# Mask copies of batches 4 to 15 issued by SyncE instead of ScalarE in a cross-attention block

## The chip, the cores and the metric

One NeuronCore of a Trainium2 chip runs the whole block. The metric is the device time of one execution in microseconds (us); lower is better.

## What is computed

The reference is a cross-attention block followed by an MLP, in float32, for 16 batches of 256 query rows and 64 context rows, 128 channels, 16 heads of 8 channels:

```python
xq = layer_norm(x, qn_w, qn_b);  ctx = layer_norm(context, cn_w, cn_b)
q = xq @ q_w;  k, v = split(ctx @ kv_w)
attn = where(xa_mask, -max, q k^T * scale);  attn = softmax(attn)
x = x + (attn v) @ proj_w + proj_b
return x + gelu(layer_norm(x) @ fc1_w + fc1_b) @ fc2_w + fc2_b
```

The mask hides context rows and is per batch; it enters the scores before the softmax.

## The kernel before

Each of the five engines has its own program, and they meet at semaphores. The attention part is a software pipeline over 16 batches, written as steps. `steps` (line 215) runs steps 0 and 1 written out, steps 2 to 9 as two turns of a hardware loop of four, and steps 10 to 14 written out again. In step i TensorE (line 1046) does, in this order: the scores of batch i (`scores`, four groups), the transposes of the row maxima of batch i+1 (`max_transposed`, line 949, matmuls of line 954), and, between and behind those, `scores_for_max` of batch i+2 (line 935, the matmuls shown as `bank<-km,qm`), the transpose and the query projection of batch i+3 (`x_transposed`, `project_q`), the numerator and denominator of batch i-1 (`bank<-pt,vbd`, `bank<-pt,vsel`) and the output projection of batch i-2. After the last step the MLP runs in chunks of four row tiles.

The scores are made twice: once as `scores_for_max`, only for the maximum of each row, and once as `scores`, transposed, for the exponentials. The first one contracts over 128 partitions of the tile `qm`, of which there are four in turn (`qm[b % 4]`). Partitions 0 to 31 hold the high part of the queries in four copies by head group (`qm<-qhl`), and partitions 64 to 127 (`RM` and up) hold the batch's mask times -2^96, once for each of the four head groups (`qm<-maskt`, 256 KB). Both arrive by DMA from other SBUF tiles and raise `qm_loaded[b % 4]`; `scores_for_max` of batch b waits for both at its first group (line 940). The second kind of score reads the query tile `qs[b % 4]`, filled by four copies of 128 KB (`qs<-qhl`), and the mask rows of `qm`.

Who issues these copies before the change:

- SyncE issues the query copies. `slots(b, turn)` (line 271) waits for ScalarE's copy of the queries' high part (`q_high`, line 488, semaphore `qhi_done`), issues `qm<-qhl` (line 277) and two `qs<-qhl` (line 281), waits for the low part (`qlo_done`, VectorE) and issues two more `qs<-qhl`. For batches 4 to 15 these stand in a loop of three turns of four. `key_slots(n)` (line 261) issues four copies of keys, `ks<-khl`, each; `key_slots(2)` and `key_slots(3)` stand between `slots(3, 3)` and `slots(4, 0)`.
- The mask copies of batches 0 to 3 are issued by SyncE (`copy_mask`, line 204, the DMA of line 207), those of batches 4 to 15 by ScalarE, in its step i for batch i+3, right behind `normalise(i + 3)` (line 469), which is two ACTIVATE instructions of line 473. In step 1 the pair stands later, behind the first exponential.

What lets ScalarE overwrite the mask rows of `qm[b % 4]`: ahead of the copy it has waited, in the step before, for all four groups of `scores(b - 4)`, by `t_mm`. A mask copy and a query copy that are in flight together share the core's DMA engines; SyncE's queue is q1 in the profile and ScalarE's is q10. The end of a step on TensorE is a wait for `qlo_done` (line 1081) and the output projection.

Of the kernel before, what the change touches and what calls it, by code (L numbers as in the profile page):

```python
# [35 lines left out]
B, N, M, C = 16, 256, 64, 128  # L36
# [25 lines left out]
def ds(start, size):  # L62
    return bass.ds(start, size)


def xattn_block(nc, x, ctx_in, mask, mask_t, weights, vecs, rows, ident_in, hsel_in, vsel_in,
                rsel_in, ident_m_in, out):
    stack = ExitStack()
    with stack:
# [3 lines left out]
        def sem(name):  # L73
            return stack.enter_context(nc.semaphore(name))
# [102 lines left out]
        t_mm, exp_done, od_mm, rden_done, on_done, pj_mm, x1_done, st2_done = (  # L177
            sem("t_mm"), sem("exp_done"), sem("od_mm"), sem("rden_done"), sem("on_done"), sem("pj_mm"),
            sem("x1_done"), sem("st2_done"))
# [8 lines left out]
        def has(b):  # L188

            return not isinstance(b, int) or 0 <= b < B  # L190
# [9 lines left out]
        def value(eng, v):  # L200

            return v if isinstance(v, int) else eng.snap(v)

        def copy_mask(eng, b, turn):

            at, pair = M * (turn % 2), value(eng, (b - turn % 2) // 2)
            eng.dma_start(
                qm[turn][RM:P, :, :].bitcast(F32),
                maskt[at:at + M, ds(pair, 1), :].bitcast(F32).to_broadcast([M, G, N]))\
                .then_inc(qm_loaded[turn], 16)  # L210
# [33 lines left out]
        @block.sync  # L244
        def _(sp):

            for par in range(2):
                sp.sem_inc(yo_free[par], 16)
            sp.dma_start(ident_m[RM:P, :], ident_m_in).then_inc(ld_i, 16)
            sp.dma_start(cs[:, :, :], ctx_in).then_inc(ld_c, 16)  # L250
            sp.dma_start(xs[:, 0:XC[1], :], x[:, 0:XC[1], :]).then_inc(ld_x[0], 16)
            sp.dma_start(vec[:, :], vecs).then_inc(ld_v, 16)
            sp.dma_start(ident[:, :], ident_in).then_inc(ld_v, 16)
            sp.dma_start(mkw[:, :, :], mask).then_inc(ld_k, 16)
            sp.dma_start(mktw[:, :], mask_t).then_inc(ld_t, 16)
            sp.dma_start(w[:, 0:W1], weights[:, 0:W1]).then_inc(ld_w, 16)
            sp.dma_start(xs[:, XC[1]:XC[2], :], x[:, XC[1]:XC[2], :]).then_inc(ld_x[1], 16)
            sp.dma_start(w[:, W1:WCOLS], weights[:, W1:WCOLS]).then_inc(ld_f, 16)
            sp.dma_start(xs[:, XC[2]:XC[3], :], x[:, XC[2]:XC[3], :]).then_inc(ld_x[2], 16)

            def key_slots(n):


                cols = slice(256 * n, 256 * n + 256)
                for part, done in enumerate((k_hi, k_split)):
                    sp.wait_ge(done, n // 2 + 1)
                    for s in (part, part + 2):
                        sp.dma_start(ks[R * s:R * s + R, :, cols].bitcast(F32), khl[:, part, cols].bitcast(F32))\
                          .then_inc(ks_loaded[n], 16)

            def slots(b, turn):


                for part, done in enumerate((qhi_done, qlo_done)):
                    sp.wait_ge(done, b + 1)
                    if part == 0:
                        sp.dma_start(qm[turn][0:R, :, :].bitcast(F32), qhl[turn % 2][:, 0, :].bitcast(F32))\
                          .then_inc(qm_loaded[turn], 16)
                    for s in range(2):
                        at = R * (2 * part + s)  # L280
                        sp.dma_start(qs[turn][at:at + R, :, :].bitcast(F32), qhl[turn % 2][:, part, :].bitcast(F32))\
                          .then_inc(qs_loaded[turn], 16)


            sp.wait_ge(mask_ready, 1)
            for b in range(2):
                copy_mask(sp, b, b)
            key_slots(0)
            for b in range(2):
                slots(b, b)  # L290
            for b in range(2, 4):
                copy_mask(sp, b, b)
            slots(2, 2)
            key_slots(1)
            slots(3, 3)
            key_slots(2)
            key_slots(3)
            with sp.Fori(0, B // 4 - 1) as t:
                for e in range(4):
                    slots(4 * t + e + 4, e)  # L300

            ov = out.rearrange("b (t p) c -> p (b t) c", p=P)

            def store(j, par):
                first, ready = value(sp, CH * j), value(sp, j + 1)
                sp.wait_ge(y_done, ready)
                sp.dma_start(ov[:, ds(first, CH), :], yo[par][:, :, :]).then_inc(yo_free[par], 16)

            with sp.Fori(0, NCH // 2 - 1) as t:
                store(2 * t, 0)  # L310
                store(2 * t + 1, 1)
            store(NCH - 2, 0)

            for half in range(2):
                sp.wait_ge(y_done, NCH + half)
                t = CH // 2 * half
                sp.dma_start(ov[:, NT - CH + t:NT - CH + t + CH // 2, :], yo[1][:, t:t + CH // 2, :])\
                  .then_inc(yo_free[1], 16)

            sp.wait_ge(yo_free[0], 16 * (NCH // 2) + 16)  # L320
            sp.wait_ge(yo_free[1], 16 * (NCH // 2) + 32)
# [117 lines left out]
        def _(act):  # L439
# [11 lines left out]
            def seeds(turn, at, n):  # L451

                act.wait_ge(var_ready, turn + 1)
                nc.scalar.activation(lnv[:, at:at + n], var[:, at:at + n], ACT.Ln).then_inc(lnv_done, 1)
                act.wait_ge(lnv_done, turn + 1)
                nc.scalar.activation(rseed[:, at:at + n], lnv[:, at:at + n], ACT.Exp, scale=-0.5)\
                    .then_inc(seed_ready, 1)
# [11 lines left out]
            def normalise(b, par):  # L469

                wait(act, xt_tr, b - 1)
                for t in range(TB):
                    last = nc.scalar.activation(  # L473
                        xn[par][:, t, :], xs[:, ds(TB * b + t, 1), :].squeeze(1), ACT.Identity,
                        bias=shift[:, ds(NC + TB * b + t, 1)], scale=rstd[:, ds(NC + TB * b + t, 1)])
                last.then_inc(xn_done, 1)
# [13 lines left out]
            def inverse(b, nd=od):  # L490

                act.wait_ge(od_mm, b + 1)
                if isinstance(b, int) and b >= B - 2:


                    act.wait_ge(on_done, b)
                nc.scalar.activation(lnd[:, :], nd[:, N:2 * N], ACT.Ln).then_inc(ln_done, 1)  # L497
                act.wait_ge(ln_done, b + 1)
                nc.scalar.activation(rden[:, :], lnd[:, :], ACT.Exp, scale=-1.0).then_inc(rden_done, 1)

            def mct_copied(b, turn):
                act.wait_ge(mct_tr, b + 1)
                nc.scalar.activation(qm[turn][RX:RX + H, 0, :], misc[RX:RX + H, 0:N], ACT.Copy)\
                    .then_inc(mct_done, 1)

            def mask_copied(b, turn):

                copy_mask(act, b, turn)

            seeds(0, 0, NC)  # L510
            act.wait_ge(ld_t, 16)
            nc.scalar.activation(maskt[:, :, :], mkt.rearrange("p (b n) -> p b n", n=N), ACT.Copy, scale=-BIG)\
# [46 lines left out]
            def step(i, turn):  # L559
                par = turn % 2  # L560


                early = isinstance(i, int) and i == 0
                late = isinstance(i, int) and i == 1
                if has(i + 3) and not early and not late:
                    normalise(i + 3, 1 - par)
                    mask_copied(i + 3, (turn + 3) % 4)
                if has(i - 2):
                    inverse(i - 2)
                for k in range(4):  # L570
                    if has(i):
                        exps(i, k, par)
                    if k == 0 and has(i + 1):
                        mct_copied(i + 1, (turn + 1) % 4)
                    if k == 0 and late:
                        act.wait_ge(scales_ready, 2)
                        normalise(i + 3, 1 - par)
                        mask_copied(i + 3, (turn + 3) % 4)
                    if k == 1 and has(i + 3):
                        x_copied(i + 3)  # L580
                    if early and k == 2:
                        seeds(2, N0, NS - N0)
                    if k == (2 if early else 3) and has(i + 3):
                        q_high(i + 3, (turn + 3) % 4)
                    if k == 1 and isinstance(i, int) and i == B - 2:
                        seeds(3, 0, NA)

            steps(act, step)

            def h_high(j, par):  # L590
# [640 lines left out]
```

## Time and profile before

| what | us |
|---|---|
| median of 3 runs | 213.64 (213.04 to 214.77) |
| time of the profiled execution | 213.05 |
| its span, first to last instruction | 211.2 |
| granted TensorE clock, mean over the span | 0.976 |

The profile is of one execution. Its rows name an instruction by engine, line and tiles (`out<-in`). SPq and ACTq are the queues in which SyncE and ScalarE issue DMAs; `PE` is TensorE, `DVE` VectorE, `ACT` ScalarE, `POOL` GpSimd. All matmuls but the transposes go through one helper and have line 895, so they are told apart by their tiles. Idle time of TensorE ahead of a matmul is put down to what released it, or to "issue" where the profile has no event for it.

### The profile page before, as it was taken

The numbers are of one execution on the slowest core, as the hardware profiler recorded it, in microseconds if no ns is written. First come the engines' busy times: TensorE is split into PE (matmuls) and PEld (weight loads), VectorE is DVE, ScalarE is ACT, GpSimd is POOL, SyncE is SP. The second block draws the span as 40 slices with busy tenths as digits, with TensorE's granted clock in tenths as the row PEclk, the third lists the DMA queues.
The fourth block names the chain that finished last, engine by engine and source line by source line (L and its number), as shares of the span: only waits on it lengthen the run. The fifth ranks groups of instructions, "written<-read, shape, count | busy, mean of one in ns | idle before, by whom it ended". The sixth has DMA issues, their size and how long they took to land.

```text
span 211.2 us, 4511 instructions
## 1 busy us (share of the span) xinstructions
PE 176.4 (84%) x1500; PEld 145.7 (69%) x1500; DVE 130.4 (62%) x350; ACT 121.2 (57%) x245; POOL 101.3 (48%) x86
## 2 busy tenths in 40 slices
PE   0046796929399999999988879989989999999984
PEld 0033485827288877788866857766679989998884
DVE  5499899854246777887776765857777631432111
ACT  6244487525447777787775664565589663355400
POOL 7410398635436887777884686722013222022200
PEclk9999999975969999999999999999999999999999
DMA  4997499999938656678763671300000110011102
GB/s 123 247 417 177 127 165 184 149 162 158 166 68 174 149 144 131 136 144 174 152 143 74 156 172 56 78 0 3 2 0 0 53 50 32 18 50 53 50 25 74
DMA packets 24113, 23.40 MB, mean 111 GB/s; under 512 B 2385, under 2 KB 22993, under 8 KB 23969
## 3 DMA queue, kind: packets, MB, share of 16 engines
q1 hardware_dynamic: 20672, 19.76, 42.5%
q10 hardware_dynamic: 3264, 3.15, 8.2%
q0 software_dynamic: 160, 0.30, 0.8%
q8 instruction: 9, 0.15, 0.3%
q14 instruction: 8, 0.06, 0.1%
HBM read 4.32 MB, written 2.10 MB: 30 GB/s over the span
## 4 chain that ended last, share of the span: by engine, by line
PE 73%; DVE 8%; DMA 7%; issue 5%; ACT 5%; SPq 1%; DVEq 0%; ACTq 0%
PE bank L895 69%; DMA ident<-in_ident 4%; DMA qm<-qhl 3%; PE bank L928 2%; PE bank L1098 2%; PE bank L954 1%; DVE cn L700 1%; ACT xn L473 1%; DVE stats L670 1%; DVE x L748 1%; ACT L605 1%; ACT pt L614 1%; DVE sa L644 0%; ACT ct L460 0%; DVE stats L765 0%
## 5 line engine op out<-in xcount | busy, mean ns | idle before, releaser
L350 POOL TENSOR_TENSOR km<-ks,hsel 32x1024 fp32r<-32x1024 f32 x16 | 30.1, 1885 | 39.2 <-PE bank L895 30.9
L740 DVE TENSOR_REDUCE mc<-bank 128x8 f32<-128x512 f32 x64 | 40.9, 681 | 8.2 <-PE bank L895 8.1
L555 ACT ACTIVATE pt<-bank 128x512 f32<-128x512 f32 x64 | 36.8, 597 | 6.6 <-PE bank L895 6.2
L895 PE MATMUL bank<-km,qm 128*128 128x256 f32 x128 | 28.9, 334 | 12.2 <-issue 8.6
L895 PE MATMUL bank<-qs,kbd 128*128 128x256 f32 x128 | 35.3, 303 | 1.5 <-ACT vraw L535 0.6
L895 PE MATMUL bank<-qm,rsel 128*128 128x256 f32 x128 | 33.5, 288 | 0.0
L614 ACT ACTIVATE pt<-bank,b 128x512 f32<-128x512 f32 x32 | 21.7, 690 | 19.3 <-PE bank L895 19.2
L427 POOL TENSOR_TENSOR cs<-x,row 128x512 f32<-128x512 f32 x8 | 10.3, 1290 | 45.1 <-DVE cn L846 31.7
L895 PEld LDWEIGHTS bank<-w,pt 128*128 128x128 f32 x256 | 29.7, 192 | 1.6 <-issue 1.0
L895 PEld LDWEIGHTS bank<-km,qm 128*128 128x128 f32 x128 | 20.4, 202 | 15.0 <-issue 13.3
L895 PE MATMUL bank<-w,pt 128*128 128x128 f32 x256 | 29.9, 275 | 0.9 <-DVE cn L846 0.9
L358 POOL TENSOR_TENSOR kbd<-ks,hsel 128x1024 fp32r<-128x1024 f32 x16 | 30.2, 1886 | 1.0 <-PE bank L895 1.0
L895 PEld LDWEIGHTS bank<-qs,kbd 128*128 128x128 f32 x128 | 25.1, 196 | 2.8 <-ACT vraw L535 0.8
L895 PE MATMUL bank<-qs,w1hl 128*128 128x512 f32 x96 | 26.3, 409 | 0.8 <-DVE qs L838 0.8
L895 PEld LDWEIGHTS bank<-qm,rsel 128*128 128x128 f32 x128 | 25.2, 197 | 0.0
L895 PEld LDWEIGHTS bank<-qs,w1hl 128*128 128x128 f32 x96 | 16.8, 189 | 4.3 <-DVE qs L838 1.0
L895 PE MATMUL bank<-pt,vbd 128*32 128x256 f32 x256 | 17.6, 393 | 0.4 <-DVE on L759 0.4
L748 DVE TENSOR_TENSOR x<-x,bank 128x256 f32 (+1 forms) x16 | 6.7, 420 | 17.8 <-PE bank L895 17.8
L846 DVE TENSOR_TENSOR cn<-bank,cs 128x512 f32<-128x512 f32 x7 | 4.8, 692 | 20.5 <-PE bank L895 20.5
L895 PE MATMUL bank<-pt,vsel 128*32 128x256 f32 x256 | 16.8, 379 | 0.0
L473 ACT ACTIVATE xn<-xs,shift,rstd 128x128 f32<-128x128 f32 (+1 forms) x32 | 14.1, 493 | 3.4 <-DVE shift L665 2.7
L497 ACT ACTIVATE lnd<-bank 128x256 f32<-128x256 f32 x16 | 6.2, 384 | 17.1 <-PE bank L895 15.1
(93 smaller groups left out, 274.3 us busy)
## 6 DMA issues: line engine op xcount, KB each, us to landing
qs<-qhl SPq DMA_DIRECT2D x64, 128.0 KB, 4.0
qm<-maskt ACTq DMA_DIRECT2D x12, 256.0 KB, 3.9
ks<-khl SPq DMA_DIRECT2D x16, 128.0 KB, 6.4
qm<-qhl SPq DMA_DIRECT2D x16, 128.0 KB, 2.8
out<-cn SPq DMA_DIRECT2D x7, 256.0 KB, 2.3
xs<-in_x SPq DMA_DIRECT2D x2, 512.0 KB, 7.2
xs<-in_x SPq DMA_DIRECT2D x1, 1024.0 KB, 11.0
qm<-maskt SPq DMA_DIRECT2D x4, 256.0 KB, 5.6
```

Of the source, the lines that this page charges most:

```text
L350: nc.gpsimd.tensor_tensor(km[par][0:R, :, :, :], ks[0:R, :, ds(M * b, M)].bitcast(F32).unsqueeze(2).to_broadcast([R, G, HG, M]), hsel[0:R, ...
L358: nc.gpsimd.tensor_tensor(kbd[par][:, :, :, :], ks[:, :, ds(M * b, M)].bitcast(F32).unsqueeze(2).to_broadcast([P, G, HG, M]), hsel[:, :].u ...
L427: nc.gpsimd.tensor_tensor(x1b[par][:, :, :], x1[:, ds(CH * j, CH), :], row[:, 1:2, :].to_broadcast([P, CH, C]), ALU.add).then_inc(x1b_done, 1)
L473: last = nc.scalar.activation(xn[par][:, t, :], xs[:, ds(TB * b + t, 1), :].squeeze(1), ACT.Identity, bias=shift[:, ds(NC + TB * b + t, 1) ...
L497: nc.scalar.activation(lnd[:, :], nd[:, N:2 * N], ACT.Ln).then_inc(ln_done, 1)
L555: nc.scalar.activation(pt[par][:, 2 * k:2 * k + 2, :], t_bank[k % 2][:, :].rearrange("p (j n) -> p j n", j=2), ACT.Exp, scale=SCALE).then_ ...
L614: nc.scalar.activation(gl[par][:, k, :], s_bank[k][:, :], ACT.Gelu, bias=b1[:, k:k + 1])\
L740: nc.vector.tensor_reduce(mc[par][:, t, RX + 8 * half:RX + 8 * half + 8], s_bank[k][:, :].rearrange("p (h m) -> p h m", m=M), AX.X, ALU.ma ...
L748: nc.vector.tensor_tensor(x1[:, ds(TB * b, TB), :], x1[:, ds(TB * b, TB), :], pj[:, 0:N].rearrange("p (t c) -> p t c", t=TB), ALU.subtract ...
L846: nc.vector.tensor_tensor(yo[par][:, :, :], t_bank[par][:, :].rearrange("p (t c) -> p t c", t=CH), x1b[par][:, :, :], ALU.add).then_inc(y_ ...
L895: return nc.tensor.matmul(o, lhsT, rhs, start=start, stop=stop, **kw)
L928: last = nc.tensor.transpose(misc[:, P * t:P * t + P], xn[par][:, t, :], ident[:, :])
```

## The change

SyncE issues the mask copies of batches 4 to 15. The copy of batch b+1 stands behind the query copies of batch b, with a wait of SyncE for `t_mm`, which is the count after the scores of batch b-3. The mask of batch 4 stands between `slots(3, 3)` and the last two groups of key copies. SyncE's loop now has two turns of four batches (4 to 11), and batches 12 to 15 are written out. ScalarE issues no DMA any more.

```diff
             slots(3, 3)
+
+            def next_mask(b, turn):
+
+                sp.wait_ge(t_mm, value(sp, 4 * b - 12))
+                copy_mask(sp, b, turn)
+
+            next_mask(4, 0)
             key_slots(2)
             key_slots(3)
-            with sp.Fori(0, B // 4 - 1) as t:
+            with sp.Fori(0, B // 4 - 2) as t:
                 for e in range(4):
                     slots(4 * t + e + 4, e)
+                    next_mask(4 * t + e + 5, (e + 1) % 4)
+            for b in range(B - 4, B):
+                slots(b, b % 4)
+                if b + 1 < B:
+                    next_mask(b + 1, (b + 1) % 4)
...
-            def mask_copied(b, turn):
-
-                copy_mask(act, b, turn)
...
                 if has(i + 3) and not early and not late:
                     normalise(i + 3, 1 - par)
-                    mask_copied(i + 3, (turn + 3) % 4)
...
                         act.wait_ge(scales_ready, 2)
                         normalise(i + 3, 1 - par)
-                        mask_copied(i + 3, (turn + 3) % 4)
```

## Rows read from the trace of the kernel before

**Rows 1.** The page: shares of the chain that ended last, by engine

```profile
PE 73%; DVE 8%; DMA 7%; issue 5%; ACT 5%; SPq 1%; DVEq 0%; ACTq 0%
```

**Rows 2.** The chain in order of time: start, us, what, attention part

```profile
51.11 6.91 DMA qm<-qhl
...
58.15 1.55 PE bank L895 x8
...
66.20 1.00 PE bank L895 x8
...
104.06 0.99 PE bank L895 x8
...
110.35 1.40 issue
...
118.23 0.57 issue
...
125.29 1.18 issue
...
132.96 4.59 PE bank L895 x52
```

**Rows 3.** Timeline, a loop step: start, us, instruction, idle before it

```profile
94.40 0.55 SPq L277 DMA_DIRECT2D qm<-qhl  x1
...
94.56 0.62 ACTq L207 DMA_DIRECT2D qm<-maskt  x1
...
94.99 3.04 SPq L281 DMA_DIRECT2D qs<-qhl  x4
...
96.03 0.38 ACT L497 ACTIVATE lnd<-bank 128x256 f32<-128x256 f32 x1 [0.89 <-PE bank L895]
...
97.56 0.74 PE L895 MATMUL bank<-km,qm 128*128 128x256 f32 x4
```

**Rows 4.** Timeline, first written-out step (batch 12's queries) and batch 15's copies

```profile
106.69 0.62 ACTq L207 DMA_DIRECT2D qm<-maskt  x1
...
106.97 0.55 SPq L277 DMA_DIRECT2D qm<-qhl  x1
...
130.16 2.57 SPq L281 DMA_DIRECT2D qs<-qhl  x4
```

**Rows 5.** DMA issues at 94.4, 106.9 (two), 121.9, 129.6; last: us to landing

```profile
qm<-qhl SPq DMA_DIRECT2D x1, 128.0 KB, 2.7
...
qm<-maskt ACTq DMA_DIRECT2D x1, 256.0 KB, 4.1
qm<-qhl SPq DMA_DIRECT2D x1, 128.0 KB, 4.7
...
qm<-qhl SPq DMA_DIRECT2D x1, 128.0 KB, 4.5
...
qm<-qhl SPq DMA_DIRECT2D x1, 128.0 KB, 2.8
```

**Rows 6.** DMA queues, windows 108.5:109 and 110:110.5: packets, MB, share of 16 engines

```profile
q10 hardware_dynamic: 85, 0.09, 85.2%
...
q1 hardware_dynamic: 175, 0.16, 96.6%
```

**Rows 7.** Batch 5's mask, issued at 51.85; its queue in 55:56, 56:57

```profile
qm<-maskt ACTq DMA_DIRECT2D x1, 256.0 KB, 8.6
...
q1 hardware_dynamic: 161, 0.15, 112.1%
...
q10 hardware_dynamic: 82, 0.08, 51.0%
```

**Rows 8.** Timeline of SyncE's queue: the last two groups of key copies

```profile
43.85 5.66 SPq L268 DMA_DIRECT2D ks<-khl  x8
```

**Rows 9.** Windows of 1 us, busy time by engine, then PEclk, DMA share, GB/s

```profile
59.00:60.00 1.00, 1.00 (x7) 1.00 (x6) 0.97 (x2) 0.00 (x0) 0.00 (x0) 0.50 0.90 141
```

**Rows 10.** Line 207 on SyncE's queue: landing of its four mask copies

```profile
DMA to landing us min/median/max: 4.6/5.6/6.4
```

## The prediction, made before the changed kernel was run

> **What bounds the kernel now.** I read the page's chain of what ended last first, then the same chain in order of time. TensorE holds 73% of it and DMA with "issue" 12% [rows 1]. In the order of time the reader is to see a regular beat in the middle, and waits at its two ends. From 104.06 to 110.35 us a step takes 6.29 us, and the chain stays on TensorE the whole time: what other engines save there is worth nothing [rows 2]. From 110.35 on, the next three steps take 22.61 us up to 132.96, where three beats would be 18.87. The difference is 3.74 us. Its visible part is the three idle pieces of 1.40, 0.57 and 1.18 us [rows 2], all ahead of the same instruction, the first `scores_for_max` of a batch; the other 0.59 us is the restart, since a matmul that follows a wait can't overlap the one in front.
>
> What are those waits? `scores_for_max` waits for the keys, for a free bank and for `qm`. The timeline of a loop step shows the order of the two copies: SyncE issues batch 10's `qm<-qhl` at 94.40, ScalarE issues batch 11's mask at 94.56, 0.16 us behind it, and TensorE uses the query copy at 97.56 [rows 3]. The copy lands 2.7 us after its issue, at 97.1 [rows 5]: 0.46 us to spare. In the first written-out step the order is turned round. ScalarE issues the mask at 106.69 and SyncE the query copy at 106.97 [rows 4]. Now the query copy takes 4.7 us and lands at 111.67 [rows 5], and TensorE, ready at 110.35, goes on at 111.75 (110.35 + 1.40). Two more steps have that order; the last of them has a landing of 4.5 us. The step after them has no mask at all, its query copy lands in 2.8 us [rows 5], and there is no gap at 132.96 [rows 2]. So a mask issued just behind the query copy costs it nothing, and one issued just ahead costs it 1.2 to 2.0 us.
>
> The queue view says why. In 108.5:109 only ScalarE's queue q10 moves data, at 85% of the engines, and in 110:110.5 it is SyncE's q1 [rows 6]: the copies are served nearly whole and in the order of issue, although they are in two queues.
>
> The other place is batch 4. Its `qm<-qhl` is issued at 51.11 and needs 6.91 us; TensorE goes on at 58.15 [rows 2]. The DMA engines are full there, with the keys' eight copies in front (q1 alone holds them in 55:56) [rows 7].
>
> **The change part by part.**
>
> *The masks leave ScalarE.* Twelve issues of 0.62 us go [rows 3]. ScalarE's next instruction behind such an issue waits 0.89 us for TensorE anyway [rows 3]. I count 0. Bounds: no loss, since only work goes; a gain of 0.1 us a step at most, because steps are TensorE's.
>
> *The masks of batches 5 to 15 go behind the query copies on SyncE.* Call the issue of `qm<-qhl` T. The four `qs` copies are issued until T + 3.16 where ScalarE issues nothing beside them (129.57 to 132.73) [rows 4], and until T + 3.63 in the loop (94.40 to 98.03) [rows 3]. One mask issue more, some 0.62 us, ends at T + 4.3 at the latest, and the beat is 6.29, so SyncE is back in its wait 2 us before it is needed. Its new wait for `t_mm` is for scores that stand ahead of this batch's query projection on TensorE, so it has been met. Nothing else is queued behind it on SyncE but the next `slots`; the stores come after the loop. The mask lands, at 4.1 us a copy [rows 5], by T + 7.8, and is used one beat after the query copy, at T + 3.16 + 6.29 = T + 9.45. That leaves 1.6 us. The next query copy is issued at T + 6.29 and would land, without anything in front, at T + 9.0. A query copy behind a mask landed 0.87 us after it (111.67 against 106.69 + 4.1) [rows 4, 5]; here that would be T + 8.7, earlier than it can arrive anyway. So it is not held up, and the three late waits go: **3.74 us**. What is late next is TensorE itself. Bounds: 3.15 us (the idle pieces alone) to 3.9 us (with small change from the loop steps); if the mask isn't done in time, a loss, priced under the rivals.
>
> *The mask of batch 4 moves behind `slots(3)`, to about 43.85.* ScalarE issued it in its step 1, ahead of batch 4's query copy, and it still is ahead; the amount in front is equal. The key copies, issued from 43.85 to 49.51 [rows 8], come 0.62 us later, and SyncE had 1.6 us left between the last of them and 51.11. 0, bounds 0.6 us lost and 0.2 us saved.
>
> *The mask of batch 5 leaves the heels of batch 4's query copy.* It was issued at 51.85, landed after 8.6 us, and its queue started only in 56:57; in 55:56 q1 had all the engines [rows 7]. So it was served behind the query copy, save on engines that lag. I take 0.3 us out of the wait to 58.15. Bounds: 0, as behind the loop's query copies, and 1.5 us, the mask's whole data time (256 KB at 0.09 MB in half a microsecond [rows 6]).
>
> *The clock.* In 59:60 TensorE was granted 0.50, that is 1.2 GHz, after it had sat idle for over 3 us up to 58.15 [rows 2, 9]. The step from there took 8.05 us (58.15 to 66.20) against 6.48 from the end of the gap at 111.75 to 118.23 [rows 2]: 1.57 us. Behind the wait of 1.40 us nothing of the kind is seen, since 6.48 is a beat and the restart. With some 3 us of idle left I expect the fall to stay: 0, bound 1.57.
>
> The sum is 3.74 + 0.3 = 4.0 us, from the profiled execution's 213.05 to 209.0. Its span of 211.2 would be 207.2. The median of the runs before is 0.6 us above that execution; part of that distance may be the same race of two queues, which the change ends. I put the median after at **209.4 us**.
>
> The Trainium skill, "DMA: Bandwidth & Descriptors", section on queues, rings and completion order, says that each DMA engine takes turns between the queues that have work, packet by packet. By that rule the mask ahead would have cost the query copy only its own data time again, about 0.4 us, and the late gaps would need another cause; by the rows the first queue is served out before the second, and that gives the 1.2 to 2.0 us.
>
> **The rivals.**
>
> *A: batch 4 gains much more.* If mask 5 took every other turn from the query copy of batch 4 over the end of the backlog, up to 1.5 us of the wait goes; idle is then 1.9 us, the clock may stay at 2.4 GHz, and another 1.57 goes. For it: that query copy is the slowest of all. Against it: q10 had nothing in 55:56 [rows 7]. Time: 209.4 - 1.2 - 1.6 = 206.6. This is what the turn-taking of the same page's section would make of batch 4.
>
> *B: the late gaps stay.* They begin exactly where the hardware loops end, so fetching the written-out code or another part of it could hold `scores_for_max`, and SyncE now gets a written-out tail too. Against it: the last step is written out as well and has no gap, and the landings of 4.7 and 4.5 us explain the idle to 0.1 us. Time: 213.3, or a little under.
>
> *C: slower, the mask is late in SyncE's queue.* SyncE's own four mask copies landed after 4.6 to 6.4 us, median 5.6 [rows 10]. If one behind four `qs` copies in one queue takes 6.0 us, it lands at T + 3.7 + 6.0 = T + 9.7, the next query copy 0.87 later, at T + 10.6, against its use at T + 9.45: 1.1 us a step, for 11 steps, 12 us, less the 4.0 gained: 221. It starts to cost at a landing of 4.9 us and makes the kernel slower than before from 5.2 us on, where 11 steps lose 0.36 us each; a landing of 5.5 loses 0.62 us in each and gives 209.4 + 6.8 = 216.2, which I take as its price. Against it: those four copies ran while other loads and key copies filled the engines, and a beat's own copies (640 KB at 0.16 MB in half a microsecond and 256 KB at 0.09) are 3.4 us of work [rows 6] in 6.29.
>
> **How the numbers follow.** The forecast has 0.69, with a range of its own from 208.4 to 211.0, and 0.02 of it lies above 211.5. A has 0.11 at 206.6, B 0.13 at 213.3, C 0.07 at 216.2. The range for 8 in 10 takes in A and the lower half of B: 206.2 to 213.0; C and the rest of B are left out. A measurement of this kernel can tell about 1% from no change, so from 211.5 to 215.8 counts as the same. Faster: 0.67 + 0.11 = 0.78. The same: 0.13 + 0.02 = 0.15. Slower: 0.07.
>
> **What would show it.** Right: beats of 6.3 us without a piece of "issue" ahead of `bank<-km,qm` in steps 10 to 12; `qm<-qhl` landing in 2.7 to 2.8 us for all of batches 5 to 15; the `qs` copies landing faster than their median of before; a mask landing in about 4 us, issued 3 to 4 us behind its batch's query copy; no ACTq issue; a wait ahead of batch 4's `scores_for_max` that is about 0.3 us shorter, with a granted clock of 0.5 behind it. Wrong: gaps at the same steps with landings of 2.7 us (B), a gap in every step (C), or a clock of 1.0 after 55 us (A).

## The result and the profile after

The changed kernel takes 209.62 us (median of 4 runs, 209.36 to 209.94) against 213.34 us of the kernel before (4 runs, 212.84 to 214.77) on the same chip. The ratio is 0.9845, 95% interval 0.9805 to 0.9886: 1.5% faster, 3.7 us between the medians. The ratios here and below compare fast executions alone, so they need not equal the ratio of the two medians (0.983 here). The prediction was 209.4. The profiled execution took 209.65 with a span of 207.8, where before had 211.2; the two spans differ by 3.4 us, and that is what the traces have to account for.

The page's chain by engine, to be read beside [rows 1], and its rows for the copies:

```profile
PE 74%; DVE 8%; DMA 7%; ACT 5%; issue 4%; SPq 1%; DVEq 0%; ACTq 0%
...
qs<-qhl SPq DMA_DIRECT2D x64, 128.0 KB, 3.3
qm<-maskt SPq DMA_DIRECT2D x16, 256.0 KB, 4.0
```

"Issue" lost a point. The `qs` copies land in 3.3 us instead of 4.0, since no mask is in front of them any more (in [rows 3] ScalarE's mask is issued between `qm<-qhl` and the first `qs<-qhl`), and all sixteen masks are SyncE's.

The chain in order of time, beside [rows 2]:

```profile
51.10 7.36 DMA qm<-qhl
...
58.59 2.07 PE bank L901 x8
...
66.39 0.99 PE bank L901 x8
...
104.21 0.99 PE bank L901 x8
...
110.49 0.96 PE bank L901 x8
...
116.76 0.97 PE bank L901 x8
...
123.02 0.95 PE bank L901 x8
...
128.63 0.34 issue
128.97 0.60 ACT pt L563
```

Four things are to be seen. First, the steps from 104.21 on are 6.28, 6.27 and 6.26 us apart, straight through the place where [rows 2] have 1.40, 0.57 and 1.18 us of "issue". Second, the wait for batch 4's query copy has not become shorter: 7.36 us instead of 6.91, and TensorE goes on at 58.59 instead of 58.15, 0.44 us later. Third, the step behind it takes 7.80 us (58.59 to 66.39) instead of 8.05, since TensorE spends less of it at the lower clock: the granted clock is back at 1.00 from about 61.5 us on, in the kernel before only from about 62.2 on. So the kernel is 0.19 us behind at 66.39 and 0.14 behind at 110.49. Fourth, at 128.63 the chain leaves TensorE for a piece that it did not have before.

In the timeline one step of SyncE's queue, which answers to [rows 4], looks like this:

```profile
107.11 0.55 SPq L277 DMA_DIRECT2D qm<-qhl  x1
107.70 2.55 SPq L281 DMA_DIRECT2D qs<-qhl  x4
110.30 0.66 SPq L207 DMA_DIRECT2D qm<-maskt  x1
```

and line 277 as a whole, all sixteen query copies, has

```profile
DMA to landing us min/median/max: 2.8/2.8/7.4
```

The copy of batch 12 at 107.11 lands in 2.8 us, where it took 4.7 [rows 5]. The mask is issued 3.2 us behind it.

### The profile page after: what moved, and what is told of

It is laid out like the page before. It is cut to its first block, busy times and chain, and to the rows that moved or that the text cites. A ratio compares the mean times of both kernels' runs of the same rounds, so it can differ in the third digit from the quotient of the medians.

```text
span 207.8 us, 4513 instructions
## 1 busy us (share of the span) xinstructions
PE 176.2 (85%) x1500; PEld 146.2 (70%) x1500; DVE 129.7 (62%) x350; ACT 121.1 (58%) x245; POOL 101.4 (49%) x86
## 4 chain that ended last, share of the span: by engine, by line
PE 74%; DVE 8%; DMA 7%; ACT 5%; issue 4%; SPq 1%; DVEq 0%; ACTq 0%
PE bank L901 69%; DMA qm<-qhl 4%; DMA ident<-in_ident 4%; PE bank L934 2%; PE bank L1104 2%; PE bank L960 1%; DVE cn L706 1%; ACT xn L485 1%; DVE stats L676 1%; DVE x L754 1%; ACT L611 1%; ACT pt L620 1%; ACT pt L563 1%; DVE mean L649 1%; ACT ct L472 0%
## 5 line engine op out<-in xcount | busy, mean ns | idle before, releaser
L901 PE MATMUL bank<-km,qm 128*128 128x256 f32 x128 | 29.7, 342 | 9.1 <-issue 4.9
L901 PEld LDWEIGHTS bank<-km,qm 128*128 128x128 f32 x128 | 21.0, 208 | 10.9 <-issue 9.9
```

The costliest lines, as they stand in the source:

```text
L901: return nc.tensor.matmul(o, lhsT, rhs, start=start, stop=stop, **kw)
```

## The experiments

All ratios are against the kernel before, measured beside each experiment on the same chip; its median lay between 213.1 and 213.4 us. The diffs show the part that matters; where masks move to SyncE, it issues them by `next_mask`, as in the change.

**The three late masks alone.** SyncE issues the masks of batches 13 to 15, ScalarE those of 4 to 12.

```diff
-                    mask_copied(i + 3, (turn + 3) % 4)
+                    if not isinstance(i, int) or i + 3 < 13:
+                        mask_copied(i + 3, (turn + 3) % 4)
```

> Only the masks of batches 13, 14 and 15 go to SyncE, behind the query copies of the batch in front; those of 4 to 12 stay on ScalarE. Order theory (the DMA engines serve copies nearly whole in the order of issue, so only the three masks that were issued ahead of a query copy cost anything): all of the gain is here, 209.2 to 209.9 us, and no wait ahead of bank<-km,qm in steps 10 to 12. Rival (the load of nine more DMA issues on ScalarE, or the masks of the loop, also count): 210.5 us or more.

Measured: 209.38 us, ratio 0.983 (0.980 to 0.985). The whole gain is here, and the three waits are gone. The chain has

```profile
110.34 0.95 PE bank L905 x8
...
116.59 0.97 PE bank L905 x8
...
122.85 0.95 PE bank L905 x8
```

**The complement.** SyncE issues the masks of batches 5 to 12, ScalarE those of 4 and 13 to 15.

```diff
-                    mask_copied(i + 3, (turn + 3) % 4)
+                    if isinstance(i, int) and i + 3 >= 13:
+                        mask_copied(i + 3, (turn + 3) % 4)
```

> The complement: the masks of batches 5 to 12 go to SyncE, those of 4 and of 13 to 15 stay on ScalarE. Order theory: the three late waits (1.4, 0.6 and 1.2 us) are there as before, 213 us, the same as before within 0.5 us. Rival (the move of the loop's masks gives part of the gain): 212 us or less.

Measured: 213.58 us, ratio 1.000 (0.998 to 1.003): moving eight of the twelve masks is worth nothing. The chain keeps the three waits, two of them shorter than in [rows 2]:

```profile
110.90 1.08 issue
...
118.47 0.58 issue
...
125.54 0.67 issue
```

**ScalarE, but behind.** All masks stay on ScalarE; in the written-out steps each stands behind `inverse(i - 2)`.

```diff
                     normalise(i + 3, 1 - par)
-                    mask_copied(i + 3, (turn + 3) % 4)
+                    if not isinstance(i, int):
+                        mask_copied(i + 3, (turn + 3) % 4)
                 if has(i - 2):
                     inverse(i - 2)
+                if isinstance(i, int) and i >= 2 and has(i + 3):
+                    mask_copied(i + 3, (turn + 3) % 4)
```

> All masks stay on ScalarE, but in the steps that are written out (2 and 10 to 12 among them; the loop is untouched) each is issued behind the two ACTIVATEs of inverse instead of ahead of them, about 2 us behind the query copy. Order theory: the three waits go without SyncE, 209.2 to 210.0 us, query copies of batches 12 to 14 land in 2.8 us. Rival (the gain comes from relieving ScalarE or from having one queue): 213 us.

Measured: 209.93 us, ratio 0.984 (0.981 to 0.987). SyncE isn't needed for the gain. The timeline shows batch 12's query copy with the mask now 2.1 us behind it; it lands in 2.8 us:

```profile
107.94 0.55 SPq L277 DMA_DIRECT2D qm<-qhl  x1
...
110.00 0.63 ACTq L207 DMA_DIRECT2D qm<-maskt  x1
```

**ScalarE, and ahead in the loop too.**

```diff
-                    normalise(i + 3, 1 - par)
                     mask_copied(i + 3, (turn + 3) % 4)
+                    normalise(i + 3, 1 - par)
```

> All masks stay on ScalarE, and in the loop too each is issued ahead of the two ACTIVATEs of normalise, so that it leaves ahead of the query copy in all eight loop steps and not in three late ones alone. Order theory: each loop step gets a wait of 0.6 to 1.4 us and a restart of 0.2, 8 steps, 219 to 226 us, query copies land in 3.9 to 4.7 us. Rival (the engines take turns packet by packet between the two queues): the query copy lands 0.4 us later, which its 0.46 us to spare covers, 213 us.

Measured: 220.17 us, ratio 1.025 (1.017 to 1.033); the runs spread from 217.2 to 224.2 and the ratio is of the two shorter ones. The profiled execution is the longest, so I read its landings and not its total. One step of it kept the good order, the first of the second turn of ScalarE's loop. In the kernel before that step differs as well: there the mask leaves 0.67 us behind the query copy (82.36 and 81.69), in the other loop steps of 62 to 101 us 0.10 to 0.20 us behind. The timeline shows the step of good order and the next one:

```profile
86.97 0.57 SPq L277 DMA_DIRECT2D qm<-qhl  x1
87.14 0.63 ACTq L207 DMA_DIRECT2D qm<-maskt  x1
...
93.16 0.64 ACTq L207 DMA_DIRECT2D qm<-maskt  x1
93.42 0.55 SPq L277 DMA_DIRECT2D qm<-qhl  x1
```

and the DMA issues at 86.97 and 93.42 have these times to landing:

```profile
qm<-qhl SPq DMA_DIRECT2D x1, 128.0 KB, 2.8
...
qm<-qhl SPq DMA_DIRECT2D x1, 128.0 KB, 4.2
```

The mask 0.17 us behind: 2.8 us. The mask 0.26 us ahead: 4.2 us. The seven other query copies from 64 to 126 us that have the mask ahead land in 4.0 to 5.2.

**One queue, mask ahead.** In the changed kernel the two calls in SyncE's loop and tail change places.

```diff
-                    slots(4 * t + e + 4, e)
                     next_mask(4 * t + e + 5, (e + 1) % 4)
+                    slots(4 * t + e + 4, e)
```

> The changed kernel with the mask of batch b+1 issued by SyncE ahead of the query copies of batch b, as soon as its scores are done, some 1.2 us before them. Order theory: in one queue too a mask ahead holds the query copy up; with this head start by 0.5 to 0.9 us, so it lands in 3.3 to 3.7 us, where 0.46 us is to spare: 0 to 0.45 us a step and a restart, 210 to 216 us. Rival (it is the second queue that costs): query copies land in 2.8 us, 209.6 us.

Measured: 218.53 us, ratio 1.024 (1.019 to 1.030). The direction is the theory's, and the size is above its range; 2.7 us of it are batch 4's, which the expectation left out (TensorE goes on at 61.28 instead of 58.59). SyncE issues the mask only 0.83 us ahead, not 1.2, for it comes when `t_mm` does, and the query copy lands in 3.5 us:

```profile
93.00 0.66 SPq L207 DMA_DIRECT2D qm<-maskt  x1
93.83 0.55 SPq L277 DMA_DIRECT2D qm<-qhl  x1
```

Batch 4's copy, with a whole mask more in front, takes 9.4 us. So it is not the second queue that costs; it is what was issued first.

**How much room is left behind.** One more copy of 256 KB a step on SyncE, into a tile that nothing reads; it adds work that the reference doesn't need.

```diff
                 copy_mask(sp, b, turn)
+                if not isinstance(b, int) or b > 4:
+                    sp.wait_ge(spare_loaded, value(sp, 16 * b - 64))
+                    sp.dma_start(spare[RM:P, :, :], maskt[0:M, 0:1, :].bitcast(F32).to_broadcast([M, G, N]))\
+                      .then_inc(spare_loaded, 16)
```

> The changed kernel with one more copy of 256 KB (a mask, into a spare tile) behind each mask of batches 5 to 15, with a wait for the one before it. It measures how much room the place on SyncE leaves (the price of the rival that forecast slower). Order theory: the engines have 3.4 us of work in a beat of 6.3, 5 us with this; the last copy's data ends about 0.6 us into the next query copy, against 0.46 us to spare: 209.6 to 213 us, query copies land in 3.0 to 3.5 us. If a single mask already filled the room, each step loses 1.6 us and more: over 225 us.

Measured: 214.17 us, ratio 1.006 (1.003 to 1.010), a little above the range. Query copies now land in 2.7 to 4.7 us, and three of them hold TensorE up. With a mask alone there was no wait in the loop, with 256 KB more there are some: the margin is under 256 KB a step.

**The key copies.** Batch 4's query copy has eight key copies in front. Here `key_slots(2)` goes behind the mask of batch 5 and `key_slots(3)` behind that of batch 6.

```diff
-            key_slots(2)
-            key_slots(3)
...
+            for b in range(4, B):
                 slots(b, b % 4)
                 if b + 1 < B:
                     next_mask(b + 1, (b + 1) % 4)
+                if b == 4:
+                    key_slots(2)
+                if b == 5:
+                    key_slots(3)
```

> The changed kernel with key_slots(2) behind the mask of batch 5 and key_slots(3) behind the mask of batch 6, instead of both ahead of batch 4's query copy; SyncE's batches 4 to 15 are written out. Theory: batch 4's query copy waits 7.4 us because eight key copies (1 MB) are in front; without them it lands in about 3 us, the 3.8 us of idle go, the clock does not fall there (another 1.3 to 1.6 us), 204 to 205.5 us. Rival (the wait is that of the mask copies or of a slow DMA start, not of the keys): 209 us. Second rival (the key copies now hold up batches 5 and 6): 206 to 208 us.

Measured: 208.50 us, ratio 0.980 (0.974 to 0.985), only 1.1 us under the changed kernel. Batch 4's copy lands in 3.0 us, as expected, but the wait moved to batch 5, and the fall of the clock with it. In the chain:

```profile
57.07 6.02 DMA qm<-qhl
...
63.33 2.07 PE bank L899 x8
```

So the keys are what batch 4 waited for, and the second rival was right about where they go, with a time 0.5 us above its range. Next, the same with `key_slots(1)` behind `slots(3)`:

```diff
             slots(2, 2)
-            key_slots(1)
             slots(3, 3)
+            key_slots(1)
```

> As e5_keys_later, and key_slots(1) goes behind slots(3) too, so that batch 3's query copy, which landed after 6.0 us, has four copies less in front. Theory: the wait of 4.3 us in step 1 falls to 1.5 to 2.5 us and the fall of the clock behind it goes or is shorter, 200 to 203 us. Rival (that wait is set by the row scales or by other copies): as e5_keys_later within 0.5 us.

Measured: 207.57 us, ratio 0.974 (0.969 to 0.979), 4.6 us above the 200 to 203 us expected and 0.4 us below the rival's range. In the profiled execution, which took 209.53, batch 3's copy lands in 2.8 us instead of 6.0; what comes last there is then VectorE's row scales, and the copies of batches 5 and 6 take 6.5 and 5.3 us. The last step spreads the eight copies of groups 2 and 3 two at a time; `half_keys` issues the high or the low half of a group:

```diff
+                if b < 8:
+                    half_keys(2 + (b - 4) // 2, b % 2)
```

> The changed kernel with key_slots(1) behind slots(3) (as e6_keys_later_all) and the eight copies of key_slots(2) and (3) two at a time behind the masks of batches 5 to 8, instead of four at a time behind two of them. Theory: what is left in e6_keys_later_all is that four key copies (512 KB) hold up the query copy of the next batch, which landed after 6.5 and 5.3 us; two (256 KB) leave it at 3.0 to 4.5 us, as one more mask did, so the waits fall from 5.7 us to 1 to 4 us: 203.5 to 206.5 us. Rival (any key copy in flight slows all others, whatever their number): 207.5 us.

Measured: 205.25 us, ratio 0.962 (0.959 to 0.965), 4.4 us under the changed kernel and inside the expected range. The three waits that are left are those of batches 5, 6 and 7:

```profile
55.58 3.88 DMA qm<-qhl
...
62.81 3.53 DMA qm<-qhl
...
69.69 4.60 DMA qm<-qhl
```

Without the move of `key_slots(1)`:

> The same spread of key_slots(2) and (3), with key_slots(1) left ahead of slots(3), so that the wait of 4.3 us for batch 3's query copy stays with its fall of the clock. Theory: 205 to 207 us; rival: 208.5 us as e5_keys_later.

Measured: 208.33 us, ratio 0.978 (0.974 to 0.981): the rival's number, not the 205 to 207 us of the theory. TensorE's waits for query copies from batch 4 on come to 3.5 us, those of the kernel with the keys in two blocks to 3.3: two copies at a time spread the wait over two batches and shortened nothing. The last two experiments differ by the place of `key_slots(1)` alone, which is worth 3.1 us here and was worth 0.9 us with the other keys in two blocks; why was not tried.

## Why the prediction held, and where it missed

*The three late waits, 3.74 us.* Right, and shown. From 110.49 the next three steps take 18.76 us, up to the first `scores_for_max` of the step after them at 129.25 (the timeline has it at 129.03; the chain dates such a matmul 0.22 us later), against 22.61 before: 3.85 us. That the cause is the order of two issues is shown from five sides: the three masks alone give all of it, the other eight nothing, ScalarE gives it too when it issues late, ScalarE takes more away when it issues early, and SyncE alone loses when it issues its mask ahead. Rival B, something in the written-out code, fell with the result, and once more with the third of these, where ScalarE's steps are written out as before and only the order differs.

*Masks behind the query copies cost nothing on SyncE.* Right. Query copies of batches 5 to 15 land in 2.8 or 2.9 us, and the mask issues end 1.7 us or more before the next query copy. Rival C needed a landing above 4.9 us for a mask; those of batches 6 to 15 landed in 3.3 to 4.5. The mask of batch 5, issued at 54.55 behind the backlog of keys, took 7.1 us, but was down at 61.65, before batch 5's query copy was even issued (63.01). The margin was told as 1.6 us for the mask itself, and one more copy of 256 KB began to cost, so there was something to rival C.

*ScalarE's twelve issues, 0.* Right as far as the complement shows it: it took eight of them off ScalarE and is level with before. The piece told of below appears only where ScalarE issues none.

*Batch 4's query copy, 0.3 us saved.* This step was wrong: the wait measured 0.44 us longer. The copy took 6.9, 6.8, 7.1 and 7.5 us in four kernels that issue mask 5 from ScalarE just behind it, and 7.4, 7.4 and 7.7 us in three that issue it 3.5 us behind it on SyncE. Mask 5 behind it costs nothing that these seven numbers show; what they vary by is larger than the term was. With one profile of each kernel it stays open whether SyncE's place is 0.3 us worse or only looks so. Rival A, by which 1.5 us would have gone here, is excluded by them. What does hold this copy up are the keys.

*The clock, 0.* Right in kind: granted 0.50 behind the wait again. The step is 0.25 us shorter, which I didn't foresee. TensorE works about 2.9 us at the lower clock (58.59 to 61.5) and did 3.4 (58.8 to 62.2); 0.5 us less at half speed make 0.2 us, an estimate from these windows.

*Not foreseen:* the piece at 128.63 in the chain above. ScalarE starts an exponential 0.60 us after the instruction in front of it instead of 0.31, and with the waits behind it that costs 0.31 us. The 0.60 is there in all seven kernels in which ScalarE issues no DMA, and near this place in none of the five in which it issues some. Its cause wasn't tried.

The sum by landmarks: -0.44, +0.25, +0.05 in the loop, +3.85, -0.31 make 3.40 us, which is the difference of the spans. The forecast had +0.3 and +3.74, which is 4.0. That the median still came out 0.2 us from the forecast is in part luck: the forecast added 0.4 us for the distance between median and profiled execution, and after the change there is none (209.62 and 209.65), so this term made up for most of the 0.6 us that the sum was too large.

On the order of service the prediction misread what it cites. The Trainium skill, "DMA: Bandwidth & Descriptors", section on queues, rings and completion order, lets a DMA engine drain a whole packet, typically 9 to 17 descriptors, from one queue before it turns to the next. The prediction took a packet to be one row of about 1 KB, as the profile counts them. For ScalarE's twelve masks the page of the kernel before has

```profile
q10 hardware_dynamic: 3264, 3.15, 8.2%
```

That is 272 of these rows for a mask, 17 for each of 16 engines if they are spread evenly. By the figure of the Trainium skill, as an estimate, a mask issued ahead would then be drained whole too. So the pair of 2.8 and 4.2 us excludes turns row by row, from which the 0.4 us were worked out, and not the rule as it stands in the Trainium skill. What does not look like turns is the backlog at batch 4. In the kernel before, ScalarE issued the mask of batch 5 at 51.85, but from 53 to 56 us q10 moved nothing while q1 had

```profile
q1 hardware_dynamic: 476, 0.43, 114.5%
```

The first packet of q10 came behind 56.25. Either the engines took no turns there, or the mask's rows came to its queue only behind all that was issued before them; the traces don't tell which. The Trainium skill, "DMA: Bandwidth & Descriptors", also says, in its section on issuing engines, that DMAs started from several engines end up on the same 16 engines and that starting them from more than one saves only issue time. With that the runs agree: 209.38 and 209.93 us with ScalarE issuing masks, 209.62 with none.

## What to carry to other kernels

When a small copy is on the critical path, look at what was issued in the microseconds before it, on every queue, and not at which queue it is in: here a copy of 256 KB issued 0.26 us earlier cost it 1.4 us, and one issued 0.17 us later cost it nothing. A race between two engines' issues can flip where a hardware loop ends: in the kernel before, ScalarE's mask left 0.10 to 0.74 us behind the query copy in its loop steps and 0.28 to 0.49 us ahead of it in the written-out steps behind them. That the loop's own bookkeeping makes the difference is likely, since the first steps of the two turns are the latest (0.74 and 0.67 us), but it was not tried. Order such issues by what has to land first. And a block of bulk copies that was moved out of one wait appeared in the next ones (batch 5; batches 5 and 6; batches 5 to 7). Cutting it in two gained 2.3 us in one pair of experiments (207.57 to 205.25) and 0.2 us in the other (208.50 to 208.33).

## What the runs showed of the hardware

Copies issued from SyncE and ScalarE within 0.1 to 0.5 us of each other were served one after the other, nearly whole, in the order of issue ([rows 6], and the landings of the fourth experiment). From 40 to 60 us of the changed kernel the engines move only 136 to 198 GB/s in a microsecond, at a share of over 100%, where the half microsecond of [rows 6] at 110 us has 324 GB/s. Two lines of the changed kernel, as TensorE goes on with batch 4, and one of a loop step of the kernel before (67:68):

```profile
58.00:59.00 1.00, 0.41 (x2) 0.42 (x3) 0.00 (x0) 0.00 (x0) 0.00 (x0) 0.55 1.14 185
59.00:60.00 1.00, 1.00 (x6) 1.00 (x6) 0.58 (x1) 0.00 (x0) 0.00 (x0) 0.50 1.09 180
...
67.00:68.00 1.00, 1.00 (x11) 1.00 (x10) 0.93 (x2) 0.78 (x3) 0.00 (x0) 1.00 1.14 177
```

The seventh number is the granted clock, the eighth the DMA share, the last GB/s. The keys alone don't explain the low rate: batch 4's query copy, issued behind them, has landed before the second line (51.10 + 7.36 = 58.46), and the third line stands long after the last key copy. What makes it was not tried; it is the largest thing left in this stretch.
